# Steps on keys and values spread over other units, a residual added in halves, and setup's loads in another order

## The chip, the cores and the metric

One core of one Trainium2 chip runs the kernel. The metric is the device time of one execution in microseconds (us), taken as the median of several runs. Engines are called PE (TensorE, matrix products), DVE (VectorE), ACT (ScalarE), POOL (GpSimd) and SP (SyncE, which here only issues transfers).

## The reference, cut to what matters

The input is x, 4 x 256 rows of 128, all float32. Block A is an attention with 16 heads of width 64, one set of keys and values for all heads, a bias per head, a mask, a null key and a layer norm at its end. Block B reads A's output as 8 sequences of 128 rows in batches of two, and is an attention with 8 query heads of width 128 and 2 key heads. Block C is a mixture of 8 experts, each row going to two. B's and C's weights are rounded to 4-bit levels (16 values per group of 128 numbers) on the chip before use, and so are B's keys and values, after their projection:

```python
k = qgroup(k)
k = k * cos + rot_half(k) * sin
k = jnp.repeat(k, rep, axis=1)
v = jnp.repeat(v, rep, axis=1)
v = qgroup(v)
scores = jnp.einsum('bhqd,bhkd->bhqk', q, k) / np.float32(np.sqrt(HD))
...
h = hidden_states + o @ qgroup(w_o).T
hn = rms(h, g2).reshape(T, D)
...
return h + moe.reshape(B, S, D)
```

`qgroup` takes the greatest and the least number of a group, forms a scale, rounds to a level, clips, and scales back. The whole returns x plus block B's and C's result.

## The kernel before, in words

The program is written engine by engine, each with its own list of instructions in a fixed order; engines wait for each other by semaphores that count up. Nothing reorders an engine's list, so an instruction that waits holds all that stands behind it on its engine.

**Setup.** SP issues the loads of x in two halves (L278, L279), of the weights Wkv and Wq, of the mask, of block B's weights (nine loads, L294) and of Wo (L295). ACT's queue issues the loads of a gain, of the null key, of the first two tiles of bias (L500), and of five small tensors, all counted on `s_small`, among them the value of the null key as a column (`vn_c`, two loads) and the output gain `gout_b` (L507). DVE takes mean and variance of x's first half (L816, L819), then of the second, copies Wkv's key part twice (L821, L822) and only then normalises the first half (L826), for which POOL has formed the inverse root (L347, L350); then the second half. POOL, after its second root, adds the causal mask to the two tiles of bias (L373). PE turns the normalised rows (L1310) and makes queries, keys, null scores and values. DVE waits for all five small loads before the null scores (L844).

**Block A** runs 8 pairs of heads in 4 units each. ACT's exponents stand at L520, and `vn_c` is first read there by a copy behind them (L538).

**Block B** has 16 units (`UNITS_B`), numbered n: a half of the batches, a pair of heads, and a tile of 128 queries (even n: the second tile, 256 keys; odd n: the first, 128 keys). For each n the engines' lists say:

- PE turns the probabilities of unit n-3 (`turn_b`, L1530), makes one half of the query products of a later head (L1500, L1501; `queries_b`), the scores of unit n (L1515, L1517), the other half of those query products, and mixes values for unit n-3 (`mix_b`, L1549). After unit 3 all query products share one bank of PSUM, so each waits until DVE has read the one before. In units 3, 7 and 11 PE turns four tiles of keys (`turn_keys`, L1484) behind the mix; the scores of units 4, 8 and 12 need these keys. Units 12 to 15 also carry the output products (L1555).
- DVE copies a turned bank (`turned_copy_b`, L1077), multiplies one query product by cosine and scale (`rope_q`, L1051), takes the row maxima of the unit's scores (`rowmax_b`, L1063), does the other query product (L1051), inverts the sums of unit n-1 (`invert_b`, L1069), and then does what the table `between` lists for n. Its entries are the steps of rounding keys and values, for one key head and one half of the batches at a time: `kv_max` (L1005), `kv_min` (L1009 and seven tiny steps L906 to L913 on levels), `kv_low` (L1034) and `kv_ints` (L1038). In units 10 to 15 hand-written lines add the steps of rounding the first experts' weights: `max13`, `min13` with levels, `low13` (L1119), `ints13` (L1125), `max2` (L1095), `min2` with levels.
- ACT copies a turned bank (L692) and a mix (L699), and takes exponents of unit n-1 (L683). Between them it scales keys and values (`scale_kv`, L646), rounds them back (`dequantise_kv`, L654) and copies turned keys (L659).
- POOL divides unit n-1's probabilities by their sums (`normalise_b`, L409), adds the two query products (`rope_sum`, L404), and in units 2, 6 and 10 then rotates a set of keys (`key_products` and `key_sum`, L434, L437, L446). In unit 11 it scales the first experts' weights (`scale13`, L415).

**Block C** has 56 units; PE makes two products (gate: L1665, L1666; up: L1669, L1670) and a sum over experts (L1690, L1695, L1698), ACT the activation (L762), DVE the product of both (`scale_up`, L1240). The second half of the rows is normalised only inside C: ACT sums squares (L612), POOL takes the root (L347, L350), then adds the residual `hx`, y plus x, in one instruction (L487), and DVE normalises four tiles (`normalise_rms`, L985) between its unit 1 and unit 2.

Of the kernel before, what the change touches and what calls it, by code (L numbers as in the profile page):

```python
# [18 lines left out]
ALU = mybir.AluOpType  # L19
# [3 lines left out]
P = 128  # L23
# [6 lines left out]
def build(nc, x, bias, cond, mask, g_in, null_bias, Wq, Wkv, Wo, g_out, w_q, w_k, w_v, w_o,  # L30
          g1, g2, w_gate, w1, w3, w2, rope_tok, rope_feat, out, dbg=None):
    B, N, D = x.shape
    T = B * N // P
    NT = B * N
    DH = cond.shape[1]
# [14 lines left out]
    with ctx:  # L50
# [113 lines left out]
        def ev(name):  # L164

            if name not in sems:
                sems[name] = sem(name)
            return sems[name]
# [107 lines left out]
        def _(sp):  # L276
            tiles_of_x = x.rearrange("b (i p) d -> p (b i) d", p=P)
            sp.dma_start(x_sb[:, 0:T // 2, :], tiles_of_x[:, 0:T // 2, :]).then_inc(s_x, 16)  # L278
            sp.dma_start(x_sb[:, T // 2:T, :], tiles_of_x[:, T // 2:T, :]).then_inc(ev("second_half_of_x"), 16)  # L279
            sp.dma_start(wkv_sb[:], Wkv).then_inc(s_wkv, 16)  # L280
# [3 lines left out]
            for n, (dst, src) in enumerate([  # L284
# [9 lines left out]
                sp.dma_start(dst, src).then_inc(ev("b_in"), 16)  # L294
            sp.dma_start(wo_sb[:], Wo.rearrange("(c p) d -> p c d", p=P)).then_inc(s_wo, 16)  # L295
            sp.wait_ge(ev("w_chain"), W_PLACE[0, 3] + 1)
            half = P // 2
# [27 lines left out]
        def _(pool):  # L325
# [157 lines left out]


            split("hn_ready", 0, "hn_split")
            root_of_squares("rms2", 1)
            pool.tensor_tensor(hx, y_sb[:], x_sb[:], ALU.add).then_inc(ev("hx_ready"), 1)  # L487
            scale2(1)
# [6 lines left out]
        @block.scalar  # L495
        def _(act):
            act.dma_start(gin_c[:], g_in.rearrange("(d o) -> d o", o=1)).then_inc(ev("gain_in"), 16)
            act.dma_start(nk_b[:], cond[0].partition_broadcast(P)).then_inc(ev("null_key_in"), 16)
            for i in (1, 0):
                act.dma_start(bias_sb[i][:], bias[0:2, i * P:(i + 1) * P, 0:(i + 1) * P].rearrange("h q k -> q h k")).then_inc(  # L500
                    s_bias1 if i else s_bias0, 16)
            for dst, src in ((nb_b[:], null_bias.partition_broadcast(P)),
                             (vn_b[:], cond[1].partition_broadcast(P)),
                             (vn_c[0:DH, :], cond[1].rearrange("(d o) -> d o", o=1)),
                             (vn_c[DH:P, :], cond[1].rearrange("(d o) -> d o", o=1)),
                             (gout_b[:], g_out.partition_broadcast(P))):
                act.dma_start(dst, src).then_inc(s_small, 16)  # L507
            act.wait_ge(s_ident, 1)
# [85 lines left out]
            act.activation(keys, ps[:, 2:4, :].rearrange("p b c -> p (b c)"), ACT.Copy, scale=float(DH) ** -0.5).then_inc(s_act0, 1)  # L594
            q_copy(0, 1)
            pair(0)
            for hp in range(1, PAIRS_A - 1):
# [104 lines left out]
            for n in range(UNITS_B):  # L702
                if n >= 3:
                    turned_copy_b(n - 3)
                if n >= 4:
                    mix_copy_b(n - 4)
                if n in (3, 7):
                    scale_kv(n // 7, 1)
                if n:
                    exps_b(n - 1)  # L710
                if n in (1, 5, 9):
                    dequantise_kv(*{1: (1, 0), 5: (0, 1), 9: (1, 1)}[n])
                if n in (3, 7, 11):
                    copy_keys(*{3: (1, 0), 7: (0, 1), 11: (1, 1)}[n])
# [88 lines left out]
        def _(dve):  # L803
# [38 lines left out]

            dve.wait_ge(s_small, 16 * 5)
            m0(dve.scalar_tensor_tensor(out=snull[:], in0=ps[:, 6, 0:T * HA].rearrange("p (t h) -> p t h", h=HA),  # L844
# [170 lines left out]
            def normalise_output(half):  # L1015
# [8 lines left out]
                for t in range(half * 4, half * 4 + 4):  # L1024
                    src = output_psum(t)
                    ins = dve.tensor_scalar(xh[:, t, :], src, mv[:, t, 0:1], rstd[:, t:t + 1], ALU.subtract, ALU.mult)
                link(ins)
                dve.tensor_tensor(y_sb[:, hs, :], xh[:, hs, :], gout_b[:].unsqueeze(1).to_broadcast([P, 4, D]),
                                  ALU.mult).then_inc(ev("rms1_y"), 1)
# [125 lines left out]
            def add_o(half, bank):  # L1155
# [5 lines left out]

            between = {0: [(kv_low, 1, 0), (kv_ints, 1, 0)], 1: [(kv_max, 0, 1)], 2: [(kv_min, 0, 1)], 3: [(kv_low, 0, 1)], 4: [(kv_ints, 0, 1)],
                       5: [(kv_max, 1, 1)], 6: [(kv_min, 1, 1)], 7: [(kv_low, 1, 1)], 8: [(kv_ints, 1, 1)]}
            for n in range(UNITS_B):
# [14 lines left out]
                if n == 11:  # L1179
                    min13(0)  # L1180
                    levels_c(0, slice(0, 2 * FG))
                if n == 12:
                    low13(0)
                if n == 13:
                    ints13(0)
                if n == 14:
                    max2(0)
                if n == 15:
# [55 lines left out]
            def add_expert(q, half, e):  # L1244

                first = q * 2 + half
                if q == 0 and e == 0:
                    dve.wait_ge(ev("hx_ready"), 1)
                if e:
# [524 lines left out]
```

## Time and profile before

| | us |
|---|---|
| median of 3 runs | 415.72 |
| lowest and highest of them | 414.42, 418.1 |
| the profiled execution, its time | 415.52 |
| the profiled execution, its span in the trace | 413.8 |

The span is what the trace covers; 1.7 us of the execution lie outside it. All positions below are microseconds from the span's start. The mean granted clock of PE over the span is 0.984 of full speed.

### The profile page before, as it was taken

Reading aid. Unit: us, or ns where it says so; the run is one execution under the profiler, and the core shown is the slowest. Engines: PE = TensorE matmul, PEld = TensorE weight load, DVE = VectorE, ACT = ScalarE, POOL = GpSimd, SP = SyncE. Lnnn points to the kernel's source line nnn. Section 1 sums busy time; section 2 is a strip of 40 time slices with the busy share of each in tenths; the row PEclk is TensorE's granted clock in tenths of the full one; section 3 lists DMA queues with packets and bytes.
Section 4 is the critical chain, followed back from the end, with each engine's and each line's share of the span. In section 5 each row is a group of like instructions: output and inputs, shape, how many; then the busy total and the mean of one; then the engine's idle time right before and its main releaser. Section 6 shows DMA issues by size and latency. Waiting matters only on the chain.

```text
span 413.8 us, 7595 instructions
## 1 busy us (share of the span) xinstructions
PE 354.8 (86%) x2626; PEld 282.5 (68%) x2626; DVE 308.7 (75%) x824; ACT 238.8 (58%) x744; POOL 159.1 (38%) x139
## 2 busy tenths in 40 slices
PE   1979898989999887577989887979799899999996
PEld 0556565656668865356767776859687687888885
DVE  3598999976762469685776775678889989895654
ACT  1369797979984436456756633556456346446331
POOL 5035464546553143568573783250620220300000
PEclk9999999999999999898989998999999999999999
DMA  6601011011100110000000012003102100000000
GB/s 205 184 28 39 14 33 34 15 40 27 40 14 2 57 33 1 2 0 0 2 0 1 2 44 77 13 19 118 44 11 80 44 2 2 0 2 3 0 26 27
DMA packets 19577, 13.28 MB, mean 32 GB/s; under 512 B 2250, under 2 KB 18644, under 8 KB 19540
## 3 DMA queue, kind: packets, MB, share of 16 engines
q1 hardware_dynamic: 14308, 9.52, 7.7%
q10 hardware_dynamic: 5232, 3.29, 2.8%
q8 instruction: 21, 0.34, 0.3%
q14 instruction: 16, 0.13, 0.1%
HBM read 12.27 MB, written 0.52 MB: 31 GB/s over the span
## 4 chain that ended last, share of the span: by engine, by line
PE 44%; DVE 21%; POOL 14%; issue 11%; ACT 7%; DMA 1%; DVEq 0%; SPq 0%; ACTq 0%; POOLq 0%
PE ps L1698 4%; DVE px L869 4%; PE ps L1690 4%; POOL qrT L404 3%; PE ps L1353 3%; PE ps L1371 3%; PE ps L1665 3%; POOL px L409 3%; PE ps L1555 3%; PE ps L1669 3%; PE ps L1335 2%; PE ps L1666 2%; PE ps L1670 2%; POOL px L378 2%; PE ps L1317 2%
## 5 line engine op out<-in xcount | busy, mean ns | idle before, releaser
L378 POOL TENSOR_TENSOR px<-px,rec 128x1024 f32<-128x1024 f32 (+1 forms) x32 | 47.0, 1470 | 63.8 <-DVE rec L882 63.8
L762 ACT ACTIVATE oT<-ps,weight_stat 128x512 f32<-128x512 f32 x56 | 38.3, 686 | 49.4 <-PE ps L1666 49.2
L520 ACT ACTIVATE px<-px,negm 128x129 f32<-128x129 f32 (+1 forms) x128 | 56.6, 448 | 10.0 <-DVE negm L877 10.0
L1240 DVE SCALAR_TENSOR_TENSOR oT<-ps,weight_stat,oT 128x512 f32<-128x512 f32 x56 | 41.7, 748 | 20.8 <-ACT oT L762 17.2
L869 DVE CUSTOM_DVE_ANT_0 px<-ps,bias 128x128 f32<-128x128 f32 (+1 forms) x128 | 37.9, 351 | 4.4 <-PE ps L1335 3.7
L409 POOL TENSOR_TENSOR px<-px,rec 128x1024 f32<-128x1024 f32 (+1 forms) x16 | 25.2, 1576 | 36.7 <-DVE rec L1069 36.6
L1371 PE MATMUL ps<-pt,v_sb 128*64 128x128 f32 x384 | 28.0, 280 | 8.7 <-DVE pt L890 5.8
L1371 PEld LDWEIGHTS ps<-pt,v_sb 128*64 128x64 f32 x384 | 20.6, 136 | 20.4 <-DVE pt L890 11.5
L1549 PE MATMUL ps<-pt,kv_sb 128*128 128x256 f32 x96 | 28.4, 440 | 5.3 <-DVE pt L1077 3.2
L890 DVE COPY pt<-ps 128x512 f32<-128x512 f32 x32 | 21.8, 680 | 14.6 <-PE ps L1353 14.6
L1353 PE MATMUL ps<-identf,px 128*128 128x128 f32 x192 | 27.5, 279 | 5.1 <-POOL px L378 5.1
L1353 PEld LDWEIGHTS ps<-identf,px 128*128 128x128 f32 x192 | 21.1, 141 | 13.8 <-issue 9.1
L1515 PE MATMUL ps<-kT,qrT 128*128 128x128 f32 (+1 forms) x128 | 29.9, 356 | 0.3 <-ACT kT L659 0.3
L1549 PEld LDWEIGHTS ps<-pt,kv_sb 128*128 128x128 f32 x96 | 20.8, 222 | 10.4 <-issue 3.0
L683 ACT ACTIVATE px<-ps,negm 128x256 f32<-128x256 f32 (+1 forms) x64 | 26.2, 443 | 2.4 <-DVE negm L1063 2.4
L1335 PE MATMUL ps<-kT,qT 64*128 64x256 f32 (+1 forms) x256 | 26.1, 324 | 0.0
L404 POOL TENSOR_TENSOR qrT<-qa,qb 128x512 f32<-128x512 f32 x16 | 20.3, 1272 | 10.9 <-DVE kv_sb L1038 5.2
L520 ACT ACTIVATION_READ_ACCUMULATOR px<-px,negm 128x1 f32 x128 | 24.4, 191 | 0.0
L1515 PEld LDWEIGHTS ps<-kT,qrT 128*128 128x128 f32 x128 | 20.6, 195 | 5.5 <-issue 1.0
L1063 DVE TENSOR_REDUCE negm<-ps 128x4 f32<-128x1024 f32 (+1 forms) x16 | 15.2, 953 | 10.7 <-PE ps L1517 10.7
L1335 PEld LDWEIGHTS ps<-kT,qT 64*128 64x128 f32 x256 | 20.9, 189 | 1.3
L692 ACT ACTIVATE pt<-ps 128x512 f32<-128x512 f32 x12 | 7.1, 595 | 24.1 <-PE ps L1530 24.1
(238 smaller groups left out, 936.1 us busy)
## 6 DMA issues: line engine op xcount, KB each, us to landing
wraw<-in_L_ffn_w SPq DMA_DIRECT2D x12, 192.0 KB, 2.6
bias<-in_fside_16xSxS ACTq DMA_DIRECT2D x8, 256.0 KB, 2.7
bias<-in_fside_16xSxS ACTq DMA_DIRECT2D x8, 128.0 KB, 2.2
k_rot<-in_L_ffn_w SPq DMA_DIRECT2D x2, 448.0 KB, 3.2
kv_sb<-in_L_ffn_w SPq DMA_DIRECT2D x2, 448.0 KB, 3.5
kv_sb<-in_L_ffn_w SPq DMA_DIRECT2D x4, 192.0 KB, 3.1
x_sb<-in_x SPq DMA_DIRECT2D x2, 256.0 KB, 4.6
wq_full<-in_L_cond_Wq SPq DMA_DIRECT2D x1, 512.0 KB, 7.0
```

Source lines behind the costliest of these rows:

```text
L378: pool.tensor_tensor(px[u][:, :, 0:W], px[u][:, :, 0:W], rec[u][:].unsqueeze(2).to_broadcast([P, 4, W]), ALU.mult).then_inc(s_norm, 1)
L404: pool.tensor_tensor(qrT[p % 3][:, hd, :], qa[f % 2][:], qb[f % 2][:], ALU.add).then_inc(ev("q_summed"), 1)
L409: pool.tensor_tensor(px[u][:, :, 0:W], px[u][:, :, 0:W], rec[u][:].unsqueeze(2).to_broadcast([P, 4, W]), ALU.mult).then_inc(ev("normalised ...
L520: ins = act.activation(px[u][:, k, 0:W + 1], px[u][:, k, 0:W + 1], ACT.Exp, bias=negm[u][:, k:k + 1], scale=-1.0, accum_out=sums[u][:, k:k ...
L762: act.activation(gate[n % NBUF], ps[:, 2 * (n % 2), :], ACT.Silu, scale=st[n // (2 * FG) % 2][:, 2, s:s + 1]).then_inc(ev("gate_ready"), 1)
L869: ins = dve.tensor_tensor_reduce(px[u][:, n, 0:W], ps[:, 2 * k + hd, b2 * W:(b2 + 1) * W], bias_sb[i][:, hd, :], -1.0, -MASKED, ALU.add, A ...
L1240: dve.scalar_tensor_tensor(out=up[n % NBUF], in0=ps[:, 2 * (n % 2) + 1, :], scalar=st[n // (2 * FG) % 2][:, 2, FG + s:FG + s + 1], in1=gat ...
L1335: ins = pe.matmul(ps[:, 2 * k + hd, b2 * W:(b2 + 1) * W], qT[r, t * P:(t + 1) * P], keys[r, b * N:b * N + W], start=False, stop=(b2 == 1), ...
L1353: ins = pe.transpose(ps[:, bank, (n % 4) * P:(n % 4 + 1) * P], px[u][:, hd * 2 + b2, jt * P:(jt + 1) * P], identf[:])
L1371: ins = pe.matmul(ps[hd * DH:(hd + 1) * DH, 6, at * P:(at + 1) * P], v_sb[:, t, :], pt[u % 2][:, blk(i, hd, b2, jt), :], start=(jt == 0), ...
L1515: pe.matmul(ps[:, bank, c0:c0 + W], qrT[n // 2 % 3][:, hd, t * P:(t + 1) * P], kT[:, kv, b * N:b * N + W], start=True, stop=False)
L1549: ins = pe.matmul(mixed[:, :, b2, :], kv_sb[:, t, KVH + kv, :], probs[:, :, b2, jt, :], start=(jt == 0), stop=(jt == i))
```

## The change

Nothing is computed otherwise. Three things move.

*Setup's loads.* The second half of x goes to ACT's queue, as its first load. Two small loads come ahead of the bias; `vn_c` and `gout_b` go to the end of SP's list of first loads, counted on a new semaphore `late_small_in`. DVE waits for two small loads instead of five; ACT waits for the late ones before block A's first exponents, DVE before the first use of `gout_b`.

```diff
-            sp.dma_start(x_sb[:, T // 2:T, :], tiles_of_x[:, T // 2:T, :]).then_inc(ev("second_half_of_x"), 16)
...
+            for dst, src in ((vn_c[0:DH, :], cond[1].rearrange("(d o) -> d o", o=1)),
+                             (vn_c[DH:P, :], cond[1].rearrange("(d o) -> d o", o=1)),
+                             (gout_b[:], g_out.partition_broadcast(P))):
+                sp.dma_start(dst, src).then_inc(ev("late_small_in"), 16)
...
+            act.dma_start(x_sb[:, T // 2:T, :], x.rearrange("b (i p) d -> p (b i) d", p=P)[:, T // 2:T, :]).then_inc(ev("second_half_of_x"), 16)
...
+            act.wait_ge(ev("late_small_in"), 48)
             pair(0)
...
-            dve.wait_ge(s_small, 16 * 5)
+            dve.wait_ge(s_small, 16 * 2)
```

*Block B's steps on keys and values.* The table of DVE gives each step to another unit, and ACT's own steps come one unit later and behind the exponents instead of ahead of them. The first experts' steps after unit 11 change places too.

```diff
-                if n in (3, 7):
-                    scale_kv(n // 7, 1)
                 if n:
                     exps_b(n - 1)
-                if n in (1, 5, 9):
-                    dequantise_kv(*{1: (1, 0), 5: (0, 1), 9: (1, 1)}[n])
+                if n in (4, 8):
+                    scale_kv(n // 8, 1)
+                if n in (2, 6, 10):
+                    dequantise_kv(*{2: (1, 0), 6: (0, 1), 10: (1, 1)}[n])
...
-            between = {0: [(kv_low, 1, 0), (kv_ints, 1, 0)], 1: [(kv_max, 0, 1)], 2: [(kv_min, 0, 1)], 3: [(kv_low, 0, 1)], 4: [(kv_ints, 0, 1)],
+            between = {0: [(kv_low, 1, 0)], 1: [(kv_ints, 1, 0)], 2: [(kv_max, 0, 1)], 3: [(kv_min, 0, 1)], 5: [(kv_low, 0, 1), (kv_ints, 0, 1)],
...
                 if n == 12:
+                    max2(0)
+                if n == 13:
                     low13(0)
-                if n == 13:
+                if n == 14:
                     ints13(0)
-                if n == 14:
-                    max2(0)
```

The second set of steps (keys 1, second half) moves alike: `kv_max` stands in unit 6 instead of 5, `kv_min` in 7 instead of 6, `kv_low` and `kv_ints` both in 9 instead of 7 and 8.

DVE's list in block B from behind the row maxima of unit 0 (`negm0` to `negm3` are the maxima of units 0 to 3, `qa` and `qb` the query products, `rec` the inverted sums); before:

```order
L1051 SCALAR_TENSOR_TENSOR qb0<-ps,sq_swap,cs_feat 128x512
L1034 SCALAR_TENSOR_TENSOR kv_sb<-kv_sb,ps 128x8x128
L1038 SCALAR_TENSOR_TENSOR kv_sb<-kv_sb,ps 128x8x128
L1051 SCALAR_TENSOR_TENSOR qa1<-ps,q_stat,cs_feat 128x512
L1063 TENSOR_REDUCE negm1<-ps 128x4
L1051 SCALAR_TENSOR_TENSOR qb1<-ps,sq_swap,cs_feat 128x512
L1069 RECIPROCAL rec0<-sums0 128x4
L1005 TENSOR_REDUCE kv_stat<-kv_sb 128x8
L1051 SCALAR_TENSOR_TENSOR qa0<-ps,q_stat,cs_feat 128x512
L1063 TENSOR_REDUCE negm2<-ps 128x4
```

and now (lines are 9 or 10 higher):

```order
L1061 SCALAR_TENSOR_TENSOR qb0<-ps,sq_swap,cs_feat 128x512
L1044 SCALAR_TENSOR_TENSOR kv_sb<-kv_sb,ps 128x8x128
L1061 SCALAR_TENSOR_TENSOR qa1<-ps,q_stat,cs_feat 128x512
L1073 TENSOR_REDUCE negm1<-ps 128x4
L1061 SCALAR_TENSOR_TENSOR qb1<-ps,sq_swap,cs_feat 128x512
L1079 RECIPROCAL rec0<-sums0 128x4
L1048 SCALAR_TENSOR_TENSOR kv_sb<-kv_sb,ps 128x8x128
L1061 SCALAR_TENSOR_TENSOR qa0<-ps,q_stat,cs_feat 128x512
L1073 TENSOR_REDUCE negm2<-ps 128x4
L1061 SCALAR_TENSOR_TENSOR qb0<-ps,sq_swap,cs_feat 128x512
L1079 RECIPROCAL rec1<-sums1 128x4
L1014 TENSOR_REDUCE kv_stat<-kv_sb 128x8
```

One of the two wide steps has gone from unit 0 to behind unit 1's inversion, and the reduction that stood there to behind unit 2's.

DVE's list from the row maxima of unit 12 on; before:

```order
L1063 TENSOR_REDUCE negm0<-ps 128x4
L1069 RECIPROCAL rec3<-sums3 128x4
L1119 SCALAR_TENSOR_TENSOR wraw<-wraw,weight_stat_0 128x1792
L1077 COPY pt0<-ps 128x512
L1063 TENSOR_REDUCE negm1<-ps 128x4
L1069 RECIPROCAL rec0<-sums0 128x4
L1125 SCALAR_TENSOR_TENSOR i13<-wraw,weight_stat_0 128x1792
```

and now:

```order
L1073 TENSOR_REDUCE negm0<-ps 128x4
L1079 RECIPROCAL rec3<-sums3 128x4
L1105 TENSOR_REDUCE weight_stat_0<-k_rot 128x7
L1087 COPY pt0<-ps 128x512
L1073 TENSOR_REDUCE negm1<-ps 128x4
L1079 RECIPROCAL rec0<-sums0 128x4
L1129 SCALAR_TENSOR_TENSOR wraw<-wraw,weight_stat_0 128x1792
```

The step on `wraw` that needs POOL's scaled weights no longer stands ahead of the copy of unit 10's turned bank and of unit 13's maxima; a reduction of other weights does.

*The residual.* POOL adds it in two halves, ahead of the second root instead of behind it, and DVE's first use waits for both.

```diff
+            def residual(half):
...
+                pool.wait_ge(ev("rms2_y"), half + 1)
+                pool.tensor_tensor(hx[:, hs, :], y_sb[:, hs, :], x_sb[:, hs, :], ALU.add).then_inc(ev("hx_ready"), 1)
...
             split("hn_ready", 0, "hn_split")
+            residual(0)
+            residual(1)
             root_of_squares("rms2", 1)
-            pool.tensor_tensor(hx, y_sb[:], x_sb[:], ALU.add).then_inc(ev("hx_ready"), 1)
             scale2(1)
```

POOL's list there, from the split of the first half on (`wq_full` is the memory that holds `hx`); before:

```order
L452 TENSOR_TENSOR x_lo<-xnT,x_hi 128x512
L347 TENSOR_SCALAR rstd<-ssq 128x4
L350 TENSOR_TENSOR rstd<-rstd,minus_half 128x4
L487 TENSOR_TENSOR wq_full<-y_sb,x_sb 128x1024
L420 TENSOR_TENSOR kv_sb<-kv_sb,weight_stat 128x896
```

and now:

```order
L455 TENSOR_TENSOR x_lo<-xnT,x_hi 128x512
L492 TENSOR_TENSOR wq_full<-y_sb,x_sb 128x512 x2
L350 TENSOR_SCALAR rstd<-ssq 128x4
L353 TENSOR_TENSOR rstd<-rstd,minus_half 128x4
L423 TENSOR_TENSOR kv_sb<-kv_sb,weight_stat 128x896
```

Behind the root comes at once the scaling of the next experts' weights.

## Rows read from the trace of the kernel before

**Rows 1.** The page's chain that ended last, shares of the span by engine

```profile
PE 44%; DVE 21%; POOL 14%; issue 11%; ACT 7%; DMA 1%; DVEq 0%; SPq 0%; ACTq 0%; POOLq 0%
```

**Rows 2.** Timeline of setup: start, duration, engine, line, instruction [idle before <-releaser]

```profile
4.33 0.87 DVE L816 BATCH_NORM_STATS2 stats<-x_sb 128x6 f32<-128x128 f32 x4 [4.33 <-DMA x_sb<-in_x]
...
7.02 0.87 DVE L816 BATCH_NORM_STATS2 stats<-x_sb 128x6 f32<-128x128 f32 x4 [1.53 <-DMA x_sb<-in_x]
...
9.73 1.29 POOL L373 TENSOR_TENSOR bias<-bias,causal 128x256 f32<-128x256 f32 x2
9.79 1.83 DVE L826 TENSOR_SCALAR xh<-x_sb,mv,rstd 128x128 f32<-128x128 f32 x4 [0.42 <-POOL rstd L350]
...
12.23 0.38 SPq L295 DMA_DIRECT2D wo_sb<-in_L_cond_Wo  x1
...
21.97 0.51 ACT L520 ACTIVATE px<-px,negm 128x257 f32<-128x257 f32 x1 [3.93 <-DVE negm L877]
```

**Rows 3.** Transfers issued in the first 40 us: size, median time from issue to landing

```profile
wo_sb<-in_L_cond_Wo SPq DMA_DIRECT2D x1, 512.0 KB, 6.6
```

**Rows 4.** Busy us by engine (instructions), granted clock, DMA, from 174 to 243.8

```profile
174.00:243.80 69.80, 58.16 (x320) 46.30 (x320) 53.29 (x87) 42.55 (x165) 44.23 (x36) 0.95 0.02 7
```

**Rows 5.** Timeline of DVE in block B, units 0 to 3

```profile
175.80 1.21 DVE L1034 SCALAR_TENSOR_TENSOR kv_sb<-kv_sb,ps 128x1024 f32<-128x1024 f32 x1
...
178.19 0.74 DVE L1051 SCALAR_TENSOR_TENSOR qa<-ps,q_stat,cs_feat 128x512 f32<-128x512 f32 x1
...
185.33 1.20 DVE L1009 TENSOR_REDUCE ps<-kv_sb 128x8 f32<-128x1024 f32 x1
...
188.51 0.74 DVE L1051 SCALAR_TENSOR_TENSOR qa<-ps,q_stat,cs_feat 128x512 f32<-128x512 f32 x1
```

**Rows 6.** Timeline of POOL in block B, unit 2: from inverted sums to rotated keys

```profile
185.50 1.04 POOL L409 TENSOR_TENSOR px<-px,rec 128x512 f32<-128x512 f32 x1 [1.70 <-DVE rec L1069]
...
190.46 1.27 POOL L446 TENSOR_TENSOR k_rot<-k_rot,wq_full 128x512 f32<-128x512 f32 x1
```

**Rows 7.** Timeline of PE in block B, units 0 to 8

```profile
175.94 0.50 PE L1500 MATMUL ps<-x_hi,wqT 128*128 128x512 f32 x1 [1.46 <-DVE qb L1051]
...
189.31 0.53 PE L1500 MATMUL ps<-x_hi,wqrT 128*128 128x512 f32 x1 [1.91 <-DVE qa L1051]
...
190.07 3.37 PE L1549 MATMUL ps<-pt,kv_sb 128*128 128x256 f32 x8
193.27 0.60 PE L1484 MATMUL ps<-identf,k_rot 128*128 128x128 f32 x4
...
201.90 0.50 PE L1500 MATMUL ps<-x_hi,wqrT 128*128 128x512 f32 x1 [0.43 <-DVE qa L1051]
...
217.25 0.60 PE L1484 MATMUL ps<-identf,k_rot 128*128 128x128 f32 x4
```

**Rows 8.** Timeline of DVE, POOL and PE in block B, units 13 to 15

```profile
247.19 2.85 DVE L1119 SCALAR_TENSOR_TENSOR wraw<-wraw,weight_stat 128x1792 f32<-128x1792 f32 x1 [2.09 <-POOL wraw L415]
...
250.86 3.54 PE L1549 MATMUL ps<-pt,kv_sb 128*128 128x256 f32 x8 [2.43 <-DVE pt L1077]
...
251.52 3.58 POOL L409 TENSOR_TENSOR px<-px,rec 128x1024 f32<-128x1024 f32 x1 [3.37 <-DVE rec L1069]
...
256.76 0.69 DVE L1077 COPY pt<-ps 128x512 f32<-128x512 f32 x1 [3.41 <-PE ps L1530]
...
263.86 1.97 PE L1549 MATMUL ps<-pt,kv_sb 128*128 128x256 f32 x8 [0.16 <-issue]
```

**Rows 9.** Timeline of DVE's normalising in B, and of block C's units 2 to 4

```profile
147.22 0.87 DVE L985 TENSOR_SCALAR xh<-y_sb,rstd 128x128 f32<-128x128 f32 x4 [2.79 <-POOL rstd L350]
...
292.32 2.36 POOL L487 TENSOR_TENSOR wq_full<-y_sb,x_sb 128x1024 f32<-128x1024 f32 x1
292.45 2.90 DVE L985 TENSOR_SCALAR xh<-y_sb,rstd 128x128 f32<-128x128 f32 x4
...
297.53 0.50 PE L1669 MATMUL ps<-x_hi,w13T_even 128*128 128x512 f32 x1 [1.33 <-DVE oT L1240]
```

More of the change, by code:

```diff
@@ L482, in _ @@
             scale2(0)
+            def residual(half):
+                hs = slice(half * 4, half * 4 + 4)
+                pool.wait_ge(ev("rms2_y"), half + 1)
+                pool.tensor_tensor(hx[:, hs, :], y_sb[:, hs, :], x_sb[:, hs, :], ALU.add).then_inc(ev("hx_ready"), 1)
             split("hn_ready", 0, "hn_split")
+            residual(0)
+            residual(1)
             root_of_squares("rms2", 1)
-            pool.tensor_tensor(hx, y_sb[:], x_sb[:], ALU.add).then_inc(ev("hx_ready"), 1)
             scale2(1)
@@ L496, in _ @@
         def _(act):
+            act.dma_start(x_sb[:, T // 2:T, :], x.rearrange("b (i p) d -> p (b i) d", p=P)[:, T // 2:T, :]).then_inc(ev("second_half_of_x"), 16)
             act.dma_start(gin_c[:], g_in.rearrange("(d o) -> d o", o=1)).then_inc(ev("gain_in"), 16)
             act.dma_start(nk_b[:], cond[0].partition_broadcast(P)).then_inc(ev("null_key_in"), 16)
+            for dst, src in ((nb_b[:], null_bias.partition_broadcast(P)),
+                             (vn_b[:], cond[1].partition_broadcast(P))):
+                act.dma_start(dst, src).then_inc(s_small, 16)
             for i in (1, 0):
@@ L501, in _ @@
                     s_bias1 if i else s_bias0, 16)
[L502 to L507, printed above, removed]
             act.wait_ge(s_ident, 1)
@@ L1027, in normalise_output @@
                 link(ins)
+                dve.wait_ge(ev("late_small_in"), 48)
                 dve.tensor_tensor(y_sb[:, hs, :], xh[:, hs, :], gout_b[:].unsqueeze(1).to_broadcast([P, 4, D]),
@@ L1159, in add_o @@
                 dve.tensor_tensor(y, ps[:, bank, :].rearrange("p (t d) -> p t d", d=D), y, ALU.add).then_inc(ev("rms2_y"), 1)
-            between = {0: [(kv_low, 1, 0), (kv_ints, 1, 0)], 1: [(kv_max, 0, 1)], 2: [(kv_min, 0, 1)], 3: [(kv_low, 0, 1)], 4: [(kv_ints, 0, 1)],
-                       5: [(kv_max, 1, 1)], 6: [(kv_min, 1, 1)], 7: [(kv_low, 1, 1)], 8: [(kv_ints, 1, 1)]}
+            between = {0: [(kv_low, 1, 0)], 1: [(kv_ints, 1, 0)], 2: [(kv_max, 0, 1)], 3: [(kv_min, 0, 1)], 5: [(kv_low, 0, 1), (kv_ints, 0, 1)],
+                       6: [(kv_max, 1, 1)], 7: [(kv_min, 1, 1)], 9: [(kv_low, 1, 1), (kv_ints, 1, 1)]}
             for n in range(UNITS_B):
@@ L1247, in add_expert @@
                 if q == 0 and e == 0:
-                    dve.wait_ge(ev("hx_ready"), 1)
+                    dve.wait_ge(ev("hx_ready"), 2)
                 if e:
```

## The prediction

> **What bounds the kernel now.** I read the chain that ended last first: PE holds 44% of it, DVE 21%, POOL 14% [rows 1], so no engine alone is the bound; time is lost where one hands to the next. So I went through the timeline stage by stage and looked at what PE waits for. Three places stand out.
>
> In setup, everything waits for x. Its first half lands at 4.33 and its second at 7.02; DVE, whose list puts the second half's statistics ahead of the first half's normalising, sits idle 1.53 us for it [rows 2].
>
> In block B's loop, a PE stall is a DVE that does something else. At 189.31 PE has waited 1.91 us for a rotated query, `qa`, which DVE starts only at 188.51, because the minimum and the levels of a key set (from 185.33) stand ahead of it [rows 5, 7]. The products behind that wait then run at half rate: eight mixes take 3.37 us, where eight took 1.97 at 263.86 [rows 7, 8]. From 174 to 243.8 PE is busy 58.16 of 69.8 us, at a granted clock of 0.95 [rows 4]. At 250.86 it is the same: PE has waited 2.43 us for a copy that DVE could not make, as DVE stood 2.09 us before `low13` for POOL's scaling and then took 2.85 us [rows 8].
>
> In block C, DVE's four normalisings take 2.90 us at 292.45, beside POOL's residual (292.32, 2.36 us); the same four took 0.87 us at 147.22 with POOL idle. PE then waits 1.33 us for DVE at 297.53 [rows 9].
>
> **The change part by part.** *Setup.* If both halves of x travel at once, the second lands between 4.33 (as soon as the first alone) and 7.02. I take 4.9 for both, near the first's row, 0.6 later for sharing. DVE then takes the first half's statistics until about 6.1 (0.87 us and the aggregation), the second half's follow, and POOL makes two roots in a row. From the second half's landing to its normalising it is 9.79 - 7.02 = 2.77 us now; from 6.1 that makes 8.9, and 9.1 as POOL's first root ends just before. That is 0.7 earlier. The four normalisings take 1.83 us because POOL's two mask additions (9.73, 1.29 us) run beside them; alone, four took 0.87 [rows 2, 9]. The bias that these additions need is now issued behind two more loads, so they may come too late to collide: up to 0.96, of which I take 0.5. PE, DVE and ACT follow in a chain up to ACT's first exponents at 21.97 [rows 2]. Sum 1.2; the ends are -1.2 (both halves land at 7.0, so that the first half's statistics start there) and 1.7. What ACT gets for it: a wait for three late loads ahead of the exponents, with everything of ACT's list behind it. Wo, in front of them on SP's queue, is issued at 12.23 and lands 6.6 us later, at 18.8 [rows 2, 3]; three small ones behind it should land near 19.5, and the exponents are due at 21.97 - 1.2 = 20.8. I cost the wait at nothing; the cover is 1.3 us.
>
> The Trainium skill ("Trainium Kernel Development and Optimization", Key Constraints) says that issuing transfers from several engines only saves the sequencer's issue time. By it this part would give about one issue, as SP's 0.38 us [rows 2], and the whole would come to 404.2 instead of 403.4.
>
> *Block B, units 0 to 12.* DVE does the same steps, so its work stays; what counts is what stands ahead of a `rope_q`, since all query products of a unit wait in one bank for it.
> (a) Unit 0 loses one of two wide steps: from 175.80 to `qa` at 178.19 they take 2.39 us, so 1.2 each [rows 5]. `qa` comes 1.2 earlier; unit 1's scores on PE leave 1.05 of it. Unit 1 gets `kv_ints` where `kv_max` stood, at the same length. So unit 1's inverted sums, and POOL's row at 185.50, come 1.05 earlier, and POOL's run of division, sum and key products, unbroken from 185.50 to 191.73 (190.46 + 1.27), ends at 190.7 [rows 6].
> (b) PE turns these keys at 193.27, 1.54 us after POOL had them, because the late and slow mixes are in its way [rows 7]. With `kv_max` (one step, 1.2 us) in unit 2 instead of minimum and levels, `qa` comes at about 186.1, the mixes start near 187.4 at full rate and end by 189.3. PE then waits for POOL, and all 1.54 are gained. DVE does minimum and levels behind unit 3's `rope_q`, while PE and ACT turn and copy the keys.
> (c) Unit 4 loses `kv_ints`, for which PE waited 0.43 at 201.90 [rows 7]: 0.45. Unit 5 gets two steps (2.4 us) for one; PE's scores of unit 6 last longer than what is then late.
> (d) Units 6 and 7 repeat (b): PE turns keys at 217.25, 24 us after 193.27, in the same pattern [rows 7]: 1.54.
> (e) Unit 8 repeats (c): 0.45.
> Sum 5.0. ACT's scaling and rounding come a unit later, in ACT's idle time; POOL reads the rounded keys only behind a division and a sum of its own (1.04 us, and 1.27 by a sum of the same shape [rows 6]), which is longer than four of ACT's steps on keys. Ends: 1.0 ((a) alone) and 5.5.
>
> *Block B, units 12 to 15.* `low13` no longer stands ahead of the copy. PE's wait of 2.43 goes, and the mixes run at full rate, 3.54 - 1.97 = 1.57 [rows 8]: 4.0. `max2`, now in unit 12, needs a load issued when the last keys are turned; it should be there 1 to 2 us ahead. `low13` and `ints13` then lie where DVE has room: it stood idle 3.41 us before 256.76 [rows 8]. What they delay, the turning of the first experts' weights, comes only after the loop. Ends: 0 and 4.3.
>
> *Residual.* DVE's four normalisings lose 2.90 - 0.87 = 2.03 [rows 9], PE's wait of 1.33 for DVE ends with them, and the rest I take from PE's units up to that wait, which are late for the same rows. POOL's scaling follows its root directly, also 2 us earlier. The halves themselves run while POOL is idle, but the first lies beside DVE's last rounding step of the experts; 0.1 for that. Sum 1.9; ends 0.7 and 2.1.
>
> Total 1.2 + 5.0 + 4.0 + 1.9 = 12.1. From the profiled execution's 415.5 this leaves 403.4; the median before is 0.2 above that execution, which I neglect.
>
> **The rivals.**
> *B, the clock falls in the new waits.* In units 3 and 7 PE now waits 1.4 us for POOL's keys. After 1.46 us of idling, products ran at full rate (0.50 us at 175.94), after 1.91 at half (3.37 us at 190.07) [rows 7]; 1.4 lies at the kinder row. If it falls, each stretch costs about 1.57: 403.4 + 3.1 = 406.5.
> *C, contention moves along.* `low13` and `ints13` meet POOL's divisions of units 12 and 13. They did so before, and the division took 3.58 us [rows 8]. If that delays the turning of unit 12, all of the 4.0 can go: 407.4. Against it: two output products of PE lie between. The Trainium skill ("GPSIMD Engine Reference", Key points) says that POOL and DVE contend when a DVE instruction has two SBUF inputs, as these two have; the 2.90 against 0.87 [rows 9] agrees for the normalisings, which have one.
> *D, POOL's pace hides part (b) to (e).* If POOL's run is not 1.05 earlier but as late as before, only waits that POOL covers go: 407.4.
> *E, slower.* The place is PE in B's loop, the mechanism its clock: if the spread steps break PE's work into pieces with waits all over, it stays at half rate. One us of PE's work at half rate then costs one us. The 58.16 us of units 0 to 12 [rows 4] hold enough for it: from 12.1 us of work on, the gain is gone, from 16.3 on the kernel is slower by over 1%. For it speaks that every stall over 1.9 us here was paid twice; against it that the change makes stalls fewer and shorter.
> *F, the loads' new order does nothing*, the second half of x lands at 6.9: 404.6, within the forecast's range.
>
> **How the numbers follow.** Forecast, with F: 0.55, its own range 401 to 405.5. B 0.15, C 0.10, D 0.08; several of them together, leaving under 1%: 0.08; E 0.04. One per cent is 4.2 us, about what a measurement tells from no change here (the three runs span 0.9%). Faster by over 1% are the forecast, B, C and D: 0.88; within 1% 0.08; slower 0.04. The range takes in B, C and D with 1.6 above them, and below the forecast the better ends of setup, loop and tail: 400 to 409.
>
> **What would show it.** Right: DVE's second batch of statistics follows the first without a wait; ACT's first exponents start near 20.8; the time from the first `rowmax_b` to unit 4's falls by about 2.5, and PE's turning of keys follows POOL's last key row at once; no 128x256 mix of eight takes over 3 us; `low13` does not stand idle 2 us for POOL; the four normalisings in C take under 1.2 us. Wrong: a wait of ACT for the late loads, half-rate products behind the key turns, a division of 3.5 us that PE waits for. If the loop gains under 2 us, what paced it was POOL and not DVE.

## The result, and the profile after

| | us |
|---|---|
| changed kernel, median of 4 runs | 404.25 (401.33 to 404.48) |
| kernel before beside it, median of 4 | 416.39 (414.42 to 418.1) |
| ratio, 95% interval | 0.9694 (0.963 to 0.9758) |
| profiled execution of the changed kernel: time, span, mean clock | 404.48, 402.7, 0.982 |

The ratio is 12.7 us (10.1 to 15.4) of the time before; 12.1 were forecast. Between the two profiled executions it is 11.0, and the missing part lies ahead of block B's loop, nearly all of it in setup.

**Setup and the first 42 us.** The timeline of setup, changed kernel (DVE, POOL, ACT; start, duration):

```profile
4.21 0.87 DVE L825 BATCH_NORM_STATS2 stats<-x_sb 128x6 f32<-128x128 f32 x4 [4.21 <-DMA x_sb<-in_x]
...
5.28 0.84 DVE L825 BATCH_NORM_STATS2 stats<-x_sb 128x6 f32<-128x128 f32 x4
...
8.27 1.11 DVE L835 TENSOR_SCALAR xh<-x_sb,mv,rstd 128x128 f32<-128x128 f32 x4 [0.23 <-POOL rstd L353]
...
13.05 0.67 POOL L376 TENSOR_TENSOR bias<-bias,causal 128x256 f32<-128x256 f32 x1 [4.82 <-DMA bias<-in_fside_16xSxS]
...
19.37 0.51 ACT L528 ACTIVATE px<-px,negm 128x257 f32<-128x257 f32 x1 [3.99 <-DMA gout_b<-in_L_cond_g_out]
```

The wait for x's second half is gone: its statistics start at 5.28 with no idle time ahead, where they stood at 7.02 behind 1.53 [rows 2]. The second normalising takes 1.11 us instead of 1.83, as the mask additions now come at 13.05. The first exponents come 2.60 us earlier. None of it is left at 118.15, where PE makes the same scores in both profiled executions. This is PE in between, before:

```profile
27.31 1.07 PE L1353 MATMUL ps<-identf,px 128*128 128x128 f32 x8 [2.31 <-POOL px L378]
...
29.54 1.09 PE L1371 MATMUL ps<-pt,v_sb 128*64 128x128 f32 x16 [0.50 <-DVE pt L890]
30.56 1.13 PE L1317 MATMUL ps<-xnT,wq_full 128*128 128x512 f32 x2
```

and the changed kernel:

```profile
24.65 1.07 PE L1363 MATMUL ps<-identf,px 128*128 128x128 f32 x8 [2.31 <-POOL px L381]
...
26.88 1.98 PE L1381 MATMUL ps<-pt,v_sb 128*64 128x128 f32 x16 [0.40 <-DVE pt L899]
28.79 2.08 PE L1327 MATMUL ps<-xnT,wq_full 128*128 128x512 f32 x2
30.65 1.92 PE L1363 MATMUL ps<-identf,px 128*128 128x128 f32 x8
```

The same wait of 2.31 us for POOL stands in both. Behind it the changed kernel's mixes and products last almost twice as long: PE is at 1.2 GHz instead of 2.4 until about 33 us (below: the clock falls), and 2.6 us of lead are spent. The view of busy time by stretch says it in one column, the granted clock (third from the right); changed kernel:

```profile
20.00:42.00 22.00, 18.85 (x150) 12.67 (x148) 17.11 (x74) 16.13 (x60) 9.02 (x7) 0.84 0.12 31
...
160.00:176.00 16.00, 9.94 (x37) 6.59 (x36) 12.05 (x20) 8.60 (x26) 7.67 (x7) 0.79 0.01 2
176.00:200.00 24.00, 20.02 (x119) 15.94 (x120) 18.19 (x33) 15.65 (x62) 17.18 (x14) 1.00 0.00 0
```

Before, the first of these stretches had 1.00 and the second 0.89:

```profile
20.00:42.00 22.00, 18.60 (x172) 13.17 (x170) 19.56 (x83) 16.77 (x62) 9.03 (x7) 1.00 0.10 31
160.00:176.00 16.00, 9.76 (x38) 6.47 (x37) 12.31 (x21) 8.87 (x26) 7.69 (x8) 0.89 0.01 2
```

In the second stretch the changed kernel drops 0.25 us behind: unit 0's maxima, next, come at 174.25 instead of 174.00.

**Block B.** The row maxima of units 0, 4, 8, 12 and 15 on DVE, before and then changed, are the marks by which to read the loop:

```profile
174.00 1.23 DVE L1063 TENSOR_REDUCE negm<-ps 128x4 f32<-128x1024 f32 x1 [2.46 <-PE ps L1517]
...
197.51 1.23 DVE L1063 TENSOR_REDUCE negm<-ps 128x4 f32<-128x1024 f32 x1 [1.31 <-PE ps L1517]
...
221.49 1.23 DVE L1063 TENSOR_REDUCE negm<-ps 128x4 f32<-128x1024 f32 x1 [1.31 <-PE ps L1517]
...
243.80 1.22 DVE L1063 TENSOR_REDUCE negm<-ps 128x4 f32<-128x1024 f32 x1
...
263.74 0.69 DVE L1063 TENSOR_REDUCE negm<-ps 128x4 f32<-128x512 f32 x1 [0.59 <-PE ps L1517]
```

```profile
174.25 1.22 DVE L1073 TENSOR_REDUCE negm<-ps 128x4 f32<-128x1024 f32 x1 [2.55 <-PE ps L1527]
...
195.25 1.23 DVE L1073 TENSOR_REDUCE negm<-ps 128x4 f32<-128x1024 f32 x1 [1.37 <-PE ps L1527]
...
217.21 1.23 DVE L1073 TENSOR_REDUCE negm<-ps 128x4 f32<-128x1024 f32 x1 [1.37 <-PE ps L1527]
...
238.89 1.22 DVE L1073 TENSOR_REDUCE negm<-ps 128x4 f32<-128x1024 f32 x1
...
254.77 0.69 DVE L1073 TENSOR_REDUCE negm<-ps 128x4 f32<-128x512 f32 x1 [0.58 <-PE ps L1527]
```

The four stretches last 21.00, 21.96, 21.68 and 15.88 us, where they lasted 23.51, 23.98, 22.31 and 19.94: shorter by 2.51, 2.02, 0.63 and 4.06. PE and POOL in units 2 and 3 of the changed kernel show why:

```profile
184.62 1.04 POOL L412 TENSOR_TENSOR px<-px,rec 128x512 f32<-128x512 f32 x1 [1.69 <-DVE rec L1079]
...
186.96 0.50 PE L1510 MATMUL ps<-x_hi,wqrT 128*128 128x512 f32 x1 [0.44 <-DVE qa L1061]
...
187.52 1.89 PE L1559 MATMUL ps<-pt,kv_sb 128*128 128x256 f32 x8
191.00 0.63 PE L1494 MATMUL ps<-identf,k_rot 128*128 128x128 f32 x4 [1.59 <-POOL k_rot L449]
```

Against [rows 6, 7]: POOL's division starts 0.9 earlier, the wait for `qa` is 0.44 instead of 1.91, the eight mixes take 1.89 instead of 3.37, and PE now waits for POOL's keys and turns them at once.

**The experts' steps.** DVE and POOL in units 13 and 14, changed kernel:

```profile
245.37 1.99 DVE L1129 SCALAR_TENSOR_TENSOR wraw<-wraw,weight_stat 128x1792 f32<-128x1792 f32 x1
245.53 3.58 POOL L412 TENSOR_TENSOR px<-px,rec 128x1024 f32<-128x1024 f32 x1 [2.28 <-DVE rec L1079]
...
251.30 2.73 POOL L412 TENSOR_TENSOR px<-px,rec 128x512 f32<-128x512 f32 x1 [2.19 <-DVE rec L1079]
```

`low13` waits for nobody and takes 1.99 us instead of 2.85 [rows 8]. It now starts 0.16 us ahead of POOL's division; before (247.19), it started 0.08 us behind this one of POOL's:

```profile
247.11 1.04 POOL L409 TENSOR_TENSOR px<-px,rec 128x512 f32<-128x512 f32 x1
```

The last section comes back to who pays. The divisions beside it and beside `ints13` are long, but PE's output products cover them. From unit 15's maxima to the first product on DVE in block C (279.94) it is 25.17 us, as before (25.18).

**Block C.** DVE and PE, changed kernel:

```profile
283.47 0.87 DVE L994 TENSOR_SCALAR xh<-y_sb,rstd 128x128 f32<-128x128 f32 x4
...
286.52 0.51 PE L1679 MATMUL ps<-x_hi,w13T_even 128*128 128x512 f32 x1 [0.68 <-DVE oT L1250]
```

The normalisings take 0.87 instead of 2.90, and PE's wait behind them 0.68 instead of 1.33 [rows 9]. From DVE's first product to the end of the span it is 122.76 us instead of 124.88.

### The profile page after: what moved, and what is told of

Its sections match the earlier page's. It is cut to its first block, busy times and chain, and to the rows that moved or that the text cites. A ratio compares the mean times of both kernels' runs of the same rounds, so it can differ in the third digit from the quotient of the medians.

```text
span 402.7 us, 7599 instructions
## 1 busy us (share of the span) xinstructions
PE 352.0 (87%) x2626; PEld 280.7 (70%) x2626; DVE 304.8 (76%) x824; ACT 238.7 (59%) x744; POOL 161.6 (40%) x140
## 4 chain that ended last, share of the span: by engine, by line
PE 31%; POOL 9%; issue 6%; DVE 6%; ACT 3%; DVEq 0%; POOLq 0%; ACTq 0%
PE ps L1708 4%; PE ps L1700 4%; PE ps L1565 3%; POOL qrT L407 3%; PE ps L1675 3%; POOL px L412 3%; PE ps L1679 3%; PE ps L1676 3%; PE ps L1680 2%; PE ps L1705 2%; PE ps L1559 2%; PE ps L1525 2%; DVE oT L1250 1%; POOL wq_full L440 1%; POOL k_rot L449 1%
## 5 line engine op out<-in xcount | busy, mean ns | idle before, releaser
L381 POOL TENSOR_TENSOR px<-px,rec 128x1024 f32<-128x1024 f32 (+1 forms) x32 | 47.0, 1468 | 60.2 <-DVE rec L891 60.2
L1250 DVE SCALAR_TENSOR_TENSOR oT<-ps,weight_stat,oT 128x512 f32<-128x512 f32 x56 | 41.6, 748 | 20.8 <-ACT oT L771 17.1
L412 POOL TENSOR_TENSOR px<-px,rec 128x1024 f32<-128x1024 f32 (+1 forms) x16 | 26.9, 1680 | 25.8 <-DVE rec L1079 25.8
L1381 PE MATMUL ps<-pt,v_sb 128*64 128x128 f32 x384 | 28.9, 286 | 8.5 <-DVE pt L899 5.7
L1381 PEld LDWEIGHTS ps<-pt,v_sb 128*64 128x64 f32 x384 | 21.3, 140 | 20.3 <-DVE pt L899 11.3
L1559 PE MATMUL ps<-pt,kv_sb 128*128 128x256 f32 x96 | 23.9, 385 | 2.9 <-ACT pt L701 1.9
L1559 PEld LDWEIGHTS ps<-pt,kv_sb 128*128 128x128 f32 x96 | 17.6, 189 | 6.7 <-ACT pt L701 2.4
L1327 PE MATMUL ps<-xnT,wq_full 128*128 128x512 f32 x32 | 19.6, 698 | 0.0
```

What stands on the lines that cost most here:

```text
L381: pool.tensor_tensor(px[u][:, :, 0:W], px[u][:, :, 0:W], rec[u][:].unsqueeze(2).to_broadcast([P, 4, W]), ALU.mult).then_inc(s_norm, 1)
L412: pool.tensor_tensor(px[u][:, :, 0:W], px[u][:, :, 0:W], rec[u][:].unsqueeze(2).to_broadcast([P, 4, W]), ALU.mult).then_inc(ev("normalised ...
L1250: dve.scalar_tensor_tensor(out=up[n % NBUF], in0=ps[:, 2 * (n % 2) + 1, :], scalar=st[n // (2 * FG) % 2][:, 2, FG + s:FG + s + 1], in1=gat ...
L1381: ins = pe.matmul(ps[hd * DH:(hd + 1) * DH, 6, at * P:(at + 1) * P], v_sb[:, t, :], pt[u % 2][:, blk(i, hd, b2, jt), :], start=(jt == 0), ...
L1559: ins = pe.matmul(mixed[:, :, b2, :], kv_sb[:, t, KVH + kv, :], probs[:, :, b2, jt, :], start=(jt == 0), stop=(jt == i))
```

## The experiments

The ratios are to runs of the kernel before on the same chip (medians 416.3 to 417.0); the gain is worked out from ratio and that median. The runs lie on three chips, so gains compare across the table better than medians.

| kernel | median, us | ratio (95%) | gain, us |
|---|---|---|---|
| loads alone | 414.26 | 0.9959 (0.9943 to 0.9975) | 1.7 |
| steps on keys and values alone | 408.74 | 0.9825 (0.9808 to 0.9842) | 7.3 |
| experts' steps alone | 412.04 | 0.9913 (0.9888 to 0.9939) | 3.6 |
| residual alone | 414.27 | 0.995 (0.9931 to 0.9968) | 2.1 |
| setup wait filled | 402.23 | 0.966 (0.9632 to 0.9687) | 14.2 |
| two waits filled | 401.9 | 0.9646 (0.9618 to 0.9674) | 14.8 |
| changed, loads as before | 404.59 | 0.9717 (0.9689 to 0.9745) | 11.8 |
| changed, x on one queue | 405.67 | 0.972 (0.9686 to 0.9755) | 11.7 |
| all waits filled | 400.26 | 0.9612 (0.959 to 0.9634) | 16.2 |
| changed, again | 403.3 | 0.9684 (0.965 to 0.9719) | 13.2 |

**Each part alone, on the kernel before.** The edits are the hunks of the diff shown above, one subject at a time.

The loads. Expected:

> Only the loads' new order, on the kernel before. The trace of the changed kernel shows ACT's first exponents at 19.37 instead of 21.97, and then PE at half rate from 26 to 33 us, after a wait of 2.31 us that PE has in both kernels; at 119.7 both stand alike. Theory (the fall of the clock takes the setup's gain back): first exponents at about 19.4; in an execution in which the granted clock falls between 26 and 33 the time is that of the kernel before, within 0.5 us, and in one in which it does not, 2.5 to 3 us shorter; the mean granted clock of the executions shows which. Rival 1 (the setup's gain of 1.2 that the prediction took): 1.2 shorter in all. Rival 2 (the fall came from elsewhere in the changed kernel, not from the loads): 2.6 shorter in all, clock 1.0 from 20 to 40.

Measured: first exponents at 19.25, the clock at 0.84 from 20 to 42 us, and at DVE's maxima of unit 0 (173.89) only 0.11 us left. The mean clock was 0.970 to 0.974 in all five executions, and there was none without the fall. Still the median is 1.7 us (1.0 to 2.4) lower: the kernel before has falls too (its mean clock in 12 executions beside these went from 0.970 to 0.984; its profiled one had 0.984, its best). One is on record at this very place: the residual alone, below, has the setup of the kernel before, and its profiled execution shows the same wait with the mixes behind it at half rate:

```profile
27.04 1.07 PE L1360 MATMUL ps<-identf,px 128*128 128x128 f32 x8 [2.31 <-POOL px L378]
...
29.27 1.98 PE L1378 MATMUL ps<-pt,v_sb 128*64 128x128 f32 x16
```

So the fall needs no new order of loads. The profiled pair shows the theory, and the medians are nearer to rival 1. What the loads are worth depends on how many falls either kernel meets, which one profile can't tell.

Keys and values. Expected:

> Only block B's steps on keys and values (DVE's table and ACT's two lines), on the kernel before. Theory: 5.0 us shorter by the prediction, 5.1 by the difference of the traces; from the first row maxima to unit 4's 21.0 us instead of 23.5, from there to unit 8's 22.0 instead of 24.0, to unit 12's 21.7 instead of 22.3; from unit 12's to unit 15's 19.9 as before. Rival (POOL paces these units): under 2 us, with PE waiting over 2 us for the turned keys.

Measured: 7.3 us, more than expected. The stretches between maxima are 21.00, 21.96 and 21.66, as forecast; the rest is a surprise. Unit 12 to 15 took 18.27 instead of 19.94, though nothing was changed there. PE in unit 13:

```profile
245.60 1.97 PE L1549 MATMUL ps<-pt,kv_sb 128*128 128x256 f32 x8 [2.44 <-DVE pt L1077]
```

The wait is that of [rows 8], 2.44 us for 2.43; the mixes behind it run at full rate, 1.97 for 3.54. A wait is not always paid a second time.

The experts' steps. Expected:

> Only the order of the first experts' steps in units 12 to 14, on the kernel before. Theory: 4.0 us shorter; from unit 12's row maxima to unit 15's 15.9 us instead of 19.9, no mix of eight over 3 us. Rival (contention with POOL's divisions moves along, or the turning of the experts' weights is late): under 2 us, with what was gained lost between unit 15's maxima and block C's first product on DVE, 25.2 us in both kernels so far.

Measured: 15.88 us from unit 12's maxima to unit 15's, mixes 1.97, and 25.17 from there to block C. The theory holds. Together with the run before, the 4.0 splits: 2.4 is the wait, 1.6 the half rate that came behind it in the profiled execution of the kernel before (behind the same wait the mixes took 3.29 us in the run of the loads alone and 2.63 in that of the residual alone). That 1.6 is in the gain of either part alone, which is one reason why the four gains sum to 14.7 and the whole to 12.7.

The residual. Expected:

> Only the residual in halves, on the kernel before. Theory: 1.9 to 2.0 us shorter, all inside block C: the four normalisings 0.9 us instead of 2.9. Rival (PE's work in C hides the late rows): under 0.7 us.

Measured: normalisings 0.87, block C from its first product to the end 122.83 instead of 124.88, and 2.1 us (1.3 to 2.9) in the medians.

**The fall behind PE's first wait.** Two products fill it:

```diff
                     if u == 3 and hp == 0:
                         pe.wait_ge(s_dve0, 32)
+                        for _ in range(2):
+                            pe.matmul(ps[:, 6, :], wq_full[:, 0:P], xnT[:, 0:HALF], start=True, stop=True)
```

> The changed kernel, with two products of 512 columns that nobody reads put on PE between its fifth query product and the first turning of probabilities, where it waits 2.31 us for POOL (22.3 to 24.65 in the trace of the changed kernel). Their results go to a bank that the first mix overwrites. Theory (PE's half rate from 26 to 33 us follows from this wait, and takes the setup's gain back): the clock stays at 1.0 from 20 to 42 us, PE's turnings stand at 117.3 instead of 119.9, and the time falls by 2.5 to 3 us to about 401.5, with a mean clock of about 0.994 in nearly all executions. Rival (the clock falls there at a time of its own, whatever PE did just before): the fall stays, same time within 0.7 us, or longer by the products.

Measured, PE:

```profile
21.65 1.88 PE L1390 MATMUL ps<-xnT,wq_full 128*128 128x512 f32 x4
24.03 1.09 PE L1363 MATMUL ps<-identf,px 128*128 128x128 f32 x8 [0.51 <-POOL px L381]
...
26.35 1.09 PE L1381 MATMUL ps<-pt,v_sb 128*64 128x128 f32 x16 [0.56 <-DVE pt L899]
27.37 1.12 PE L1327 MATMUL ps<-xnT,wq_full 128*128 128x512 f32 x2
```

The clock is 1.00 from 20 to 42 us, and unit 0's maxima come at 172.19 instead of 174.25. The gain, 14.2 us, is 1.0 to 1.5 above the changed kernel's 12.7 and 13.2, not 2.5 to 3, and the intervals overlap; two of the four executions have a mean clock of 0.994 or more, not nearly all. The trace is as the theory has it, but the next two profiles have no fall here either, without a fill, so this run alone does not show that the fill did it. The last pair of runs does.

The loads taken back, in the changed kernel. Expected:

> The changed kernel with the loads in the order before. Theory (the setup's gain comes back as a loss at half rate where PE waits 2.31 us, in most executions): the same as the changed kernel within 0.7 us, about 404.3, first exponents at 22.0 and the clock at 1.0 from 20 to 42 us. Rival (the loads bring what the runs of the loads alone showed, 1.7): about 405.8.

Measured: 404.59, first exponents at 22.16, clock 1.00 from 20 to 42 and 0.994 or 0.995 as mean in four of five executions. So in the changed kernel the loads brought 0.9 to 1.4 us by the gains (11.8 here, 12.7 and 13.2 with them), between theory and rival and with intervals that overlap. Where the mean clock was 0.994 or 0.995 they show: 404.02 to 404.64 here, 401.33 to 401.91 in the changed kernel's three such executions.

Both halves of x on SP's queue again:

```diff
+            sp.dma_start(x_sb[:, T // 2:T, :], tiles_of_x[:, T // 2:T, :]).then_inc(ev("second_half_of_x"), 16)
...
-            act.dma_start(x_sb[:, T // 2:T, :], x.rearrange("b (i p) d -> p (b i) d", p=P)[:, T // 2:T, :]).then_inc(ev("second_half_of_x"), 16)
```

> The changed kernel with both halves of x on SP's queue, one behind the other, as the kernel before had them; the small loads and the bias stay as changed, so ACT's queue begins with the gain. Theory (two queues carry the halves at once): the second half lands at about 7, ACT's first exponents come at 21 to 22 instead of 19.37. Rival (it was the bias and small loads that delayed the second half): it lands by 5.5 and the exponents stay at 19.4 to 19.8. What the time does depends on whether the clock falls between 26 and 33.

Measured, DVE and PE:

```profile
6.15 0.87 DVE L825 BATCH_NORM_STATS2 stats<-x_sb 128x6 f32<-128x128 f32 x4 [0.66 <-DMA x_sb<-in_x]
...
25.53 1.06 PE L1363 MATMUL ps<-identf,px 128*128 128x128 f32 x8 [2.31 <-POOL px L382]
...
27.76 1.09 PE L1381 MATMUL ps<-pt,v_sb 128*64 128x128 f32 x16 [0.50 <-DVE pt L899]
```

The truth lies between: 7.02 in the kernel before, 6.15 here, 5.28 or earlier with two queues; the exponents come at 20.25. By these single profiles two queues are 0.9 of the 2.6 us; the small loads and the bias behind the rest are 1.7. And the same wait of 2.31 us had no fall behind it in this execution (402.38, mean clock 0.994); the other four had 0.977 to 0.983 and 404.61 to 406.04.

**The waits in block B.** Fourteen products fill the wait of 3.44 us for the first rotated keys:

```diff
+            for _ in range(14):
+                pe.matmul(ps[:, 1, :], wqT[:, 0, :], x_hi[:, 0:HALF], start=True, stop=True)
             pe.wait_ge(ev("kv_scaled"), 1)
             turn_keys(0, 0)
```

> As the kernel with the filled setup wait, and 14 products of 512 columns that nobody reads ahead of the first turning of keys in block B, where PE waits 3.44 us for POOL (165.5 to 168.97); they go to a bank that the first scores overwrite. In the trace of the changed kernel the work from 168.97 to 172.9 then runs at half rate in part (turning 1.09 us instead of 0.63, two scores 1.19 and 1.14 instead of 0.60). Theory: another 1.5 to 2.0 us shorter, about 399.8, granted clock 1.0 from 160 to 176. Rival (POOL's keys are what the first maxima wait for, and PE's half rate is hidden behind DVE or the null of queries): under 0.5 us.

Measured: 1.00 from 160 to 176 us, unit 0's maxima at 170.65; but the median is 401.9, 0.3 below the one fill. PE in unit 7 shows where the rest went:

```profile
209.35 0.63 PE L1496 MATMUL ps<-identf,k_rot 128*128 128x128 f32 x4 [1.60 <-POOL k_rot L449]
...
211.75 1.05 PE L1527 MATMUL ps<-kT,qrT 128*128 128x256 f32 x2
...
212.70 1.17 PE L1527 MATMUL ps<-kT,qrT 128*128 128x256 f32 x2
```

Behind the new wait for keys the scores take 1.05 and 1.17 us instead of 0.59 and 0.65. Unit 8's maxima come 10.09 us after unit 7's, 1.63 later than in the changed kernel. This is the prediction's rival B, near its price of 1.57, in unit 7 alone.

So these waits are filled too:

```diff
                 if n in (3, 7, 11):
                     pe.wait_ge(ev("q_rotated"), 2 * (n + 5))
+                    for _ in range(3 if n == 11 else 6):
+                        pe.matmul(ps[:, 7, :], wqT[:, 0, :], x_hi[:, 0:HALF], start=True, stop=True)
```

> As the kernel with two filled waits, and products of 512 columns that nobody reads (six in units 3 and 7, three in unit 11) ahead of the turning of the keys there, where PE waits 1.6, 1.6 and 0.8 us for POOL; the turned keys overwrite their bank. In the run with two filled waits the clock fell in unit 7 or behind it: unit 8's row maxima came 10.09 us after unit 7's, against 8.46 in the changed kernel. Theory (that fall follows PE's wait of 1.6 us for the turned keys, and takes 1.6 us of what the second fill gave): no fall from 160 to 265 us, unit 8's maxima 8.5 us after unit 7's, mean clock 0.998 or more, about 400.5. Rival (the fall is tied to something else, or the products delay the turning): unit 8's maxima over 9.5 us after unit 7's, 401.9 or more.

> The changed kernel as it is, on the same chip and beside the same runs of the kernel before as the kernel with three filled waits. Theory (the half rate from 26 to 33 us comes in most of its executions, not in all): two kinds of executions, one near 404.4 with a mean clock of 0.982 or 0.983, one near 401.4 with 0.994; the fills are worth 3 to 4 us against the first kind and about 1 against the second. Rival: one kind alone, whose clock does not tell the time.

Both ran on one chip. All waits filled: unit 8's maxima 8.41 after unit 7's, and

```
all waits filled    us 399.56 399.58 400.26 400.56 401.12         mean clock 0.999 0.999 1.0 1.0 1.0
changed, again      us 401.61 401.91 402.35 404.25 405.13 405.18  mean clock 0.994 0.994 0.986 0.983 0.983 0.983
```

The changed kernel's profiled execution (404.25) fell in part of the first stretch and in unit 7's:

```profile
20.00:42.00 22.00, 17.38 (x152) 12.03 (x150) 19.19 (x82) 18.41 (x69) 10.45 (x8) 0.92 0.11 31
...
200.00:225.00 25.00, 22.74 (x126) 18.19 (x124) 18.59 (x32) 17.02 (x69) 16.05 (x14) 0.93 0.00 0
```

Both theories hold in the main: the clock tells the changed kernel's time within about 1 us, though one execution lies between the two kinds (402.35), and the fills are worth 4.0 to 4.9 us against the first kind and 1.4 to 1.7 against the second, more than expected. The products that nobody reads make the fastest kernel here, 3.0 us below the changed one by the medians, with intervals apart, and no execution of it has a mean clock under 0.999.

## Why the prediction was right, and where it was not

*Loop, units 0 to 12: right.* 5.0 were forecast; 69.80 became 64.64, 5.16. Its steps: (a) and (b) 2.59 forecast, 2.51 measured; (c) and (d) 1.99 and 2.02; (e) 0.45 and 0.63. POOL's keys were ready at 190.85 and PE turned them at 191.00, after a wait of 1.59 where 1.4 was forecast. Rival D is out. Rival B did not come in this execution; it came in the profile of the changed kernel again, where unit 8's maxima stand 10.10 us after unit 7's instead of 8.46.

*Units 12 to 15: right, 4.0 and 4.06.* The 2.43 of the wait is the part that the change removes; that 1.57 of half rate stood behind it was chance (above), and so is the closeness of the two numbers. Rival C's contention moved as feared, to divisions of 3.58 and 2.73 us, and cost nothing: 25.17 us to block C, both times. The Trainium skill's rule ("GPSIMD Engine Reference", Key points) is that POOL and DVE contend when DVE has two SBUF inputs. The rows agree that they meet: POOL paid, 3.58 us for 1.89 alone, while `low13` kept 1.99. The prediction takes the normalisings' 2.90 for agreement too, but they have one SBUF input, so they are no case of two.

*Residual: right,* 1.9 forecast, 2.1 alone.

*Setup: the term of 1.2 was mis-sized, twice.* At the first exponents it was 2.6. The step that failed is "0.6 later for sharing", which put the end of the first half's statistics at 6.1: the second half's started at 5.28, and its normalising at 8.27 instead of the 9.1 forecast. The mask additions came too late to collide at all, 0.72 instead of 0.5. The last 0.4 is PE, whose key products took 2.42 us instead of 2.83; that is luck, as they took 2.12 in the run of the residual alone, with the loads as before. Then the profiled execution paid 2.6 back, at a place that the prediction never weighed. Rival B named the mechanism and its price, but put it into units 3 and 7 only; the wait of 2.31 us in block A, which the profile before had without a fall behind it, was not looked at. It also speaks against rival E's "every stall over 1.9 us here was paid twice": at 27.31 one of 2.31 was not. The profiled execution thus came to 404.5, about rival F's number, for another reason than F's.

The Trainium skill ("Trainium Kernel Development and Optimization", Key Constraints: several issuing engines save only issue time) would give ACT's issue at 0.80 instead of SP's second at 1.28, 0.48 us. With nothing else changed, the second half was there at 6.15 from one queue and by 5.28 from two, 0.87 or more (the first half, too, was 0.12 earlier). Here the measurement differs, and decides.

*The wait for the late loads was not nothing; its cover of 1.3 us was gone.* `gout_b` was issued at 14.71 and landed 4.6 us later, at 19.3, as forecast (19.5); but the exponents were due at 19.4 instead of 20.8. In the profiled execution they start 0.26 us after the start of the last `negm` step, as where nothing else is waited for (0.26 in the run of the loads alone). In the run of the changed kernel again they started 0.84 after it, in that of the filled setup wait 0.76: 0.6 and 0.5 us of waiting for `gout_b`, in front of exponents that don't need it. The prediction had named such a wait as a sign of being wrong.

*Why the total still fits.* 12.1 forecast, 12.7 (10.1 to 15.4) by the ratio, 11.0 by the two profiles: loop, experts and residual make 11.3 of it, and setup lies between 0 and 2.6 by the execution. That the total came this close is in part luck: a setup gain larger than forecast and a fall of the clock that nobody forecast offset each other.

## What to carry to other kernels

A stall of PE can be paid twice, once as the wait and once as half-rate work behind it; so a gain ahead of such a stall may be gone behind it. Check the granted clock of each stretch ahead of concluding from one profile, and compare the clocks of several executions. Where a wait can't be removed, products that nobody reads, into a bank that the next product overwrites, kept the clock here, and the kernel was the faster for it. For a fixed list on one engine, cost each wide step by what stands behind it: the same steps cost 5 us less behind the work that others wait for.

## What was not expected of the hardware

- The length of a wait did not tell whether the clock falls. Behind 2.31 us at the same place it fell in four profiles (both of the changed kernel, the loads alone, the residual alone) and not in five others; behind 2.43 or 2.44 us in unit 13 it fell in three and not in the fourth; behind 1.57 to 1.61 us in unit 7 it fell in two and not in five. What decides this beside the wait stays open; that it needs the wait is shown by the fills.
- Who pays for contention went by who started first. DVE's normalising started 0.13 us after POOL's addition and took 2.90 us for 0.87 [rows 9]. `low13`, started 0.08 us after POOL's division, took 2.85 for 1.99, while the division kept its 1.04; started 0.16 us ahead of another, it kept 1.99, and the division took 3.58 for 1.89. Every profile with one of these meetings shows it so. The later one ended about its own time after the first had ended (`low13` 1.89 us after the division; the division 1.75 after `low13`), as if it had stood still until then. No run changed the start alone.
